# Twelve tiles of the post-attention rows computed inside the attention loop, and expert lists built in chunks of 2, 6 and 8

**Trace summary.** One profiled execution on the slowest core, in us unless ns is written; L12 is line 12 of the kernel. 1 busy time (PEld: TensorE's weight loads), 2 busy tenths in 40 slices (PEclk: granted clock), 3 DMA queues, 4 the chain that ended last, 5 costly groups with the idle time before them and its releaser, 6 DMA issues.

```text
span 446.0 us, 7402 instructions
## 1 busy us (share of the span) xinstructions
PE 337.8 (76%) x2635; PEld 244.8 (55%) x2648; DVE 270.4 (61%) x944; ACT 162.4 (36%) x317; POOL 234.5 (53%) x217
## 2 busy tenths in 40 slices
PE   6977779999998877697977786877676488665710
PEld 2614527778777634465456674656565366454610
DVE  6588978978884889757759779866332211221010
ACT  4241167655553585122324222333232123222300
POOL 4043037646542400000077877788888788887752
PEclk9588669999999969979888879999888976889675
DMA  6428973000000403542112332333333233333321
GB/s 165 120 78 253 290 262 92 3 2 1 1 2 1 127 1 106 140 135 87 49 51 40 49 46 42 47 40 48 49 46 43 46 47 46 47 47 47 46 18 17
DMA packets 39475, 30.96 MB, mean 69 GB/s; under 512 B 7810, under 2 KB 34728, under 8 KB 39440
## 3 DMA queue, kind: packets, MB, share of 16 engines
q1 hardware_dynamic: 27055, 20.82, 15.9%
q0 software_dynamic: 12384, 9.68, 15.3%
HBM read 18.53 MB, written 11.95 MB: 68 GB/s over the span
## 4 chain that ended last, share of the span: by engine, by line
PE 36%; DVE 20%; POOL 20%; issue 13%; DMA 5%; SPq 3%; ACT 3%; POOLq 0%; DVEq 0%; ACTq 0%
POOL out_dram L652 14%; POOL arC L638 6%; DVE arB L1543 5%; PE ps L823 4%; PE ps L834 4%; PE ps L738 4%; PE ps L824 3%; DMA arC<-rows,rowi 3%; PE ps L668 3%; PE ps L1045 3%; PE ps L1055 3%; SPq L535 2%; PE ps L862 2%; DMA out_dram<-arC,toki 1%; DVE oh L1294 1%
## 5 line engine op out<-in xcount | busy, mean ns | idle before, releaser
L652 POOL DMA_INDIRECT out_dram<-arC,toki x64 | 104.5, 1632 | 29.1 <-issue 16.7
L1658 DVE TENSOR_SCALAR arC<-ps,arC 128x128 f32<-128x128 f32 x64 | 19.5, 346 | 96.8 <-PE ps L1055 96.8
L1045 PE MATMUL ps<-arC,arA 128*128 128x256 f32 (+1 forms) x192 | 66.3, 486 | 15.5 <-ACT arC L1253 15.5
L638 POOL DMA_INDIRECT arC<-rows,rowi x64 | 64.2, 1003 | 23.6 <-issue 18.9
L1055 PEld LDWEIGHTS ps<-arA,arC 128*128 128x128 f32 (+1 forms) x384 | 60.9, 236 | 5.7 <-issue 3.0
L1261 ACT ACTIVATE arC<-ps,bup 128x256 f32<-128x256 f32 (+1 forms) x96 | 43.2, 472 | 49.0 <-PE ps L1045 48.7
L1055 PE MATMUL ps<-arA,arC 128*128 128x128 f32 (+1 forms) x384 | 59.6, 316 | 0.8 <-DVE arC L1658 0.8
L1045 PEld LDWEIGHTS ps<-arC,arA 128*128 128x128 f32 (+1 forms) x192 | 37.4, 213 | 30.2 <-ACT arC L1253 23.4
L1253 ACT ACTIVATE arC<-ps 128x256 f32<-128x256 f32 x32 | 12.3, 383 | 86.1 <-PE ps L1032 86.1
L1543 DVE SCALAR_TENSOR_TENSOR arB<-arB,cand 128x288 bf16<-128x288 f32 x84 | 39.2, 517 | 1.0
L1032 PE MATMUL ps<-cf,arC 128*128 128x128 f32 x64 | 14.7, 314 | 29.7 <-DMA arC<-rows,rowi 29.7
(11 more groups left out here) (261 smaller groups left out, 668.7 us busy)
## 6 DMA issues: line engine op xcount, KB each, us to landing
out_dram<-arC SPq DMA_DIRECT2D x16, 256.0 KB, 2.2
arA<-in_w_up SPq DMA_DIRECT2D x1, 1364.0 KB
arA<-in_w_down SPq DMA_DIRECT2D x1, 1360.0 KB
arA<-factors SPq DMA_DIRECT2D x6, 216.0 KB
rows<-arB SPq DMA_DIRECT2D x1, 1024.0 KB
arC<-rows,rowi POOLq DMA_INDIRECT x64, 2.6
out_dram<-arC,toki POOLq DMA_INDIRECT x64
arA<-factors SPq DMA_DIRECT2D x6, 144.0 KB
```

What stands on the lines that cost most here:

```text
L638: pool.indirect_dma_start(xg[:, e % 4, h, :], None, table, bass.IndirectOffsetOnAxis(ap=rowi[:, 2 * e + h:2 * e + h + 1], axis=0))\
L652: pool.indirect_dma_start(out, bass.IndirectOffsetOnAxis(ap=toki[:, 2 * n + h:2 * n + h + 1], axis=0), eo[:, n % 4, h, :], None, compute_o ...
L1045: mm(ps[0:n, 1 + k, 0:CAP], wup[:, e // GS, k * P:k * P + n], xgT[:, e % 2, :], start=True, stop=True).then_inc(up_ready, 1)
```

**Timings so far.**

- time, median of 3 runs: 444.49 us (442.57 to 447.78)
- profiled execution, its own time: 447.79 us
- its span: 446.0 us
- PE busy: 337.8 us (76%)
- DVE busy: 270.4 us (61%)
- POOL busy: 234.5 us (53%)
- ACT busy: 162.4 us (36%)
- share of the chain that ended last: PE / DVE / POOL / issue / DMA: 36% / 20% / 20% / 13% / 5%
- L652 POOL, scatters with add, x64: 104.5 us, 1632 ns each
- L638 POOL, gathers, x64: 64.2 us, 1003 ns each
- L1543 DVE, the search's counts, the 84 of one form: 39.2 us, 517 ns each
- L823 and L824 PE, the context, x256 each: 28.3 us and 27.5 us

**Task.**

```python
h = tok(x, emb_table, proj_w, proj_b)
h = h + attn(layernorm(h), norm_gamma, w_qkv, w_out, out_gamma)
h = h + ffn(layernorm(h), W_router, b_router, W_up, b_up, W_down, b_down)

# attn: q, k, v of 8 heads x 64; q softmax over the head's 64, k softmax over the sequence
context = einsum('bhnd,bhne->bhde', k, v)
out = layer_norm(einsum('bnf,cf->bnc', einsum('bhde,bhnd->bhne', context, q), w_out), out_gamma)

# ffn: 32 experts, 8 groups of 4 share W_up, k = 8192 // 32 = 256 tokens for each expert
Sm = softmax(xf @ W_router + b_router)
G_ek, idx_ek = top_k(Sm.T, k)
act = silu(xf[idx_ek] @ W_up[group] + b_up)
Eout = act @ W_down[expert] + b_down
y = zeros.at[idx_ek].add(G_ek[..., None] * Eout)
```

**Patch.** In the attention's tail: PE makes the h0 rows of 16 tiles in turn 19 of the loop, ahead of `rows_out(14)` (banks 0, 2, 3, 4), and those of the last two tiles behind `rows_out(15)`. DVE makes the attention's scale for tiles 0 to 11 and h1 of tiles 0 to 3 behind the rows of sequence 13, and h1 of tiles 4 to 11 behind those of sequence 14. The scale of the other six tiles and their h1 come after the stats of tiles 0 to 7. The token differences (`g0`) move to turn 6 of the attention loop, the turning of the weights behind the first transposes of h1, and 11 filling matmuls there (`spin(11, 6)`) are dropped. The logits are scaled in four pieces. In the lists: chunks of 2, 6, 8, 8 and 8 experts instead of four of 8; the last four sequences' `token_rows` stand in rounds 12 and 13 of the search instead of one each in rounds 12 and 13 and two behind the marks; the gathers' rows of the first pair are listed ahead of its tokens, and the list of the second pair waits for the second chunk.

```diff
+        BANKS4 = (0, 2, 3, 4, 1)
+        EARLY = 3
+        CHUNKS = ((0, 2), (2, 8), (8, 16), (16, 24), (24, 32))
-        SECOND = {10: 2, 12: 3}
+        SECOND = {10: 3, 12: 4}
-        RANKS, SUMS = (4, 5, 5, 5), (5, 7, 7, 7)
+        RANKS, SUMS = (4, 0, 5, 5, 5), (5, 1, 7, 7, 7)
...
@@ PE, attention
+            def h0_tiles(k):
+
+                i0, n = TILES4[k]
+                for i in range(n):
+                    last = expand(ps[:, BANKS4[k], i * P:(i + 1) * P], i0 + i, HC, HC + D)
+                last.then_inc(h0_again, 1)
...
+                if n == NB + 1:
+                    pe.wait_ge(q_shifted, NB)
+                    pe.wait_ge(k_exp_ready, NB)
+                    pe.wait_ge(u_scaled, NB)
+                    for k in range(4):
+                        h0_tiles(k)
...
-            for k, (i0, n) in enumerate(TILES4):
-                for i in range(n):
-                    last = expand(ps[:, k, i * P:(i + 1) * P], i0 + i, HC, HC + D)
-                last.then_inc(h0_again, 1)
-                if k == 1:
-                    rows_out(B - 1)
+            rows_out(B - 1)
+            h0_tiles(4)
...
-            turn(lambda i0, i1: pxw[:, i0 * EH:i1 * EH], (7, 5))
-            spin(11, 6)
...
+                if k == 2:
+                    pe.wait_ge(weights_spread, 1)
+                    pe.wait_ge(rows_taken, B)
+                    turn(lambda i0, i1: pxw[:, i0 * EH:i1 * EH], (7, 7))
...
@@ PE, search and lists
             for k in range(ROUNDS):
                 total(0, k)
-                if k < ROUNDS - 1:
+                if k < ROUNDS - 3:
                     token_rows(k)
                     spin(4, 4)
+                elif k < ROUNDS - 1:
+                    token_rows(2 * k - ROUNDS + 3)
+                    token_rows(2 * k - ROUNDS + 4)
+                else:
+                    spin(3, 4)
             thresholds(0)
             total(0, ROUNDS)
             marks(0)
-            token_rows(B - 2)
             spin(5, 4)
             ranks(0)
-            token_rows(B - 1)
-            spin(4, 0)
+            spin(3, 3)
             blocks(0)
-            spin(2, 0)
+            spin(3, 3)
...
             slots(0)
+            spin(9, 3)
             ranks(1)
-            spin(8, 0)
+            spin(6, 3)
+            blocks(1)
+            spin(3, 3)
             slots(1)
-            spin(6, 0)
+            spin(3, 3)
...
             gathered(0)
+            spin(2, 3)
             up(0)
             gathered(1)
-            blocks(1)
+            ranks(2)
             down(0)
             for e in range(E):
                 if e + 1 < E:
                     up(e + 1)
+                if e == 0:
+                    blocks(2)
...
@@ ACT
+                if n == NB - 1:
+                    A_(dum2, wrt[:, E:E + 1], ACT.Sqrt)
+                if n == NB:
+                    act.wait_ge(att_var, 1)
+                    A_(rstd[:, 0:4 * EARLY], lnv[:, 0:4 * EARLY], ACT.Sqrt).then_inc(att_std, 1)
...
@@ DVE, attention
+            def h1_rows(k):
+
+                i0, n = TILES4[k]
+                dve.wait_ge(h0_again, k + 1)
+                for i in range(i0, i0 + n):
+                    ins = vec.scalar_tensor_tensor(out=h1[:, i, :], in0=ao[:, i, :], scalar=rstd[:, i:i + 1],
+                                                   in1=ps[:, BANKS4[k], (i - i0) * P:(i - i0 + 1) * P],
+                                                   op0=ALU.mult, op1=ALU.add)
+                ins.then_inc(h1_ready, 1)
...
+                    if b == B - 3:
+                        dve.wait_ge(rows_taken, B - 2)
+                        att_variance(slice(0, 4 * EARLY))
+                        dve.wait_ge(att_std, 1)
+                        done(vec.reciprocal(rstd[:, 0:4 * EARLY], rstd[:, 0:4 * EARLY]))
+                        h1_rows(0)
+                    if b == B - 2:
+                        for k in range(1, EARLY):
+                            h1_rows(k)
...
             done(row_stats(0, 8))
             row_var(slice(0, 8))
+            dve.wait_ge(att_std, 2)
+            done(vec.reciprocal(rstd[:, 4 * EARLY:NB], rstd[:, 4 * EARLY:NB]))
+            for k in range(EARLY, 5):
+                h1_rows(k)
             row_stats(8, 12)
             row_factors(slice(0, 8), 1)
...
+            scaled_logits(0, 1)
+            scaled_logits(1, 2)
             row_factors(slice(8, NB), 2)
             dve.wait_ge(ln2_factors, 2)
...
+            scaled_logits(2, 4)
+            done(scaled_logits(4, 5))
...
@@ DVE, lists
             scanned(0)
-            scanned(1)
             chosen(0)
             firsts(0)
-            steps(0, 4)
-            listed(0)
+            steps(0, 2)
+            listed_rows(0)
+            scanned(1)
+            listed_tokens(0)
+            chosen(1)
+            firsts(1)
+            steps(2, 4)
             listed(1)
-            chosen(1)
+            scanned(2)
             steps(4, 8)
-            firsts(1)
+            chosen(2)
             for e in range(E):
...
                 scaled(e)
+                if e == 0:
+                    firsts(2)
```

More of the change, by code:

```diff
@@ L441, in program, with half_of, cols_of, width_of @@
         TILES4 = [(4 * k, min(4, NB - 4 * k)) for k in range(5)]
+        BANKS4 = (0, 2, 3, 4, 1)
+        EARLY = 3
         TOTALS = (5, 5)
-        SECOND = {10: 2, 12: 3}
+        CHUNKS = ((0, 2), (2, 8), (8, 16), (16, 24), (24, 32))
+        SECOND = {10: 3, 12: 4}
         LISTED = {0: 2, 1: 3, 3: 4, 5: 5, 7: 6, 8: 7, 11: 8} | {e: e // 2 + 3 for e in range(13, E - 6, 2)}
         SPREAD = (4, 5)
-        RANKS, SUMS = (4, 5, 5, 5), (5, 7, 7, 7)
+        RANKS, SUMS = (4, 0, 5, 5, 5), (5, 1, 7, 7, 7)
         MARKS = ((0, 1, 2, 3), (5, 7, 5, 7))
+        def half_of(k):
+            return CHUNKS[k][0] // EH
+        def cols_of(k):
+            e0, e1 = CHUNKS[k]
+            return slice((e0 - EH * half_of(k)) * NTT, (e1 - EH * half_of(k)) * NTT)
+        def width_of(k):
+            return (CHUNKS[k][1] - CHUNKS[k][0]) * NTT
         block = ctx.enter_context(nc.Block())
@@ L866, in _ @@
             pe.wait_ge(q_exp_ready, NB)
-            pe.wait_ge(k_exp_ready, NB)
-            pe.wait_ge(u_scaled, NB)
-            for k, (i0, n) in enumerate(TILES4):
-                for i in range(n):
-                    last = expand(ps[:, k, i * P:(i + 1) * P], i0 + i, HC, HC + D)
-                last.then_inc(h0_again, 1)
-                if k == 1:
-                    rows_out(B - 1)
+            rows_out(B - 1)
+            h0_tiles(4)
             def turn(tile, banks):
+                c = 2 * P if banks[0] == banks[1] else 0
                 for k in range(2):
                     tp(ps[:, banks[0], k * P:(k + 1) * P], tile(8 * k, 8 * k + 8), ident)
-                tp(ps[0:2 * EH, banks[1], 0:P], tile(B, NB), ident).then_inc(pairs_turned, 1)
-            pe.wait_ge(weights_spread, 1)
+                tp(ps[0:2 * EH, banks[1], c:c + P], tile(B, NB), ident).then_inc(pairs_turned, 1)
             pe.wait_ge(context_scaled, B)
-            pe.wait_ge(rows_taken, B)
-            turn(lambda i0, i1: pxw[:, i0 * EH:i1 * EH], (7, 5))
-            spin(11, 6)
             for k in range(6):
@@ L964, in ranks @@
             def ranks(k):
[L966 to L971, removed]
+                c, n = cols_of(k), CHUNKS[k][1] - CHUNKS[k][0]
+                e0 = CHUNKS[k][0] - EH * half_of(k)
+                o = ps[:, RANKS[k], 0:width_of(k)]
+                pe.wait_ge(dve_marks, 2 * half_of(k) + 2)
+                pe.wait_ge(act_marks, 2 * half_of(k) + 2)
+                pe.wait_ge(needs_ready, half_of(k) + 1)
+                if k == 2:
                     pe.wait_ge(blocks_copied, 2)
-                if k >= 2:
-                    pe.wait_ge(pd_ready, k + 1)
+                if k >= 3:
+                    pe.wait_ge(pd_ready, k)
                 mm(o, cbv("tiebig"), eqT[:, c], start=True, stop=False)
                 mm(o, cbv("gtbig"), gtT[:, c], start=False, stop=False)
-                mm(o.rearrange("p (e t) -> p e t", e=8), cbv("onesb")[0:EH],
-                   dneed[:, 8 * (k % 2):8 * (k % 2) + 8].unsqueeze(2).broadcast_to([EH, 8, NTT]), start=False, stop=False)
+                mm(o.rearrange("p (e t) -> p e t", e=n), cbv("onesb")[0:EH],
+                   dneed[:, e0:e0 + n].unsqueeze(2).broadcast_to([EH, n, NTT]), start=False, stop=False)
                 pe.wait_ge(eq_summed, k + 1)
@@ L982, in blocks @@
             def blocks(k):
-                c = slice(k % 2 * 512, k % 2 * 512 + 512)
+                e0, e1 = CHUNKS[k]
+                n = e1 - e0
                 pe.wait_ge(places_ready, k + 1)
-                if k >= 1:
+                if k >= 3:
                     pe.wait_ge(blocks_copied, 2 * k)
[L988 to L991, removed]
+                mm(ps[:, SUMS[k], 0:n], cbv("before"), cq[:, e0:e1], start=True, stop=True)
```

(96 more changed lines are left out.)

7 lines of the change are left out of this document (4 added, 3 removed).

**Forecast.** A serial line of attention, logits, search, first list and first gather, then the expert loop, was taken to set the end. Terms 3.5 + 3.0 - 0.5 = 6 us gave 438.5 us, 8 times in 10 between 434.5 and 443 us.

**Outcome.** Faster: a run takes 1.5% less time than it did.

The kernel takes 439.3 us (437.33 to 439.68, four runs) beside 444.38 us before (442.57 to 447.78, four runs): ratio 0.985, 95% interval 0.9802 to 0.9898, so it is faster by 1.0 to 2.0%. The profiled execution took 439.22 us with a span of 437.4 us; the one before took 447.79 us, 3.4 us above its median, so the two spans differ by more (8.6 us) than the medians (5.1 us). The ratios and their intervals leave out the executions over 1.5% above the fastest of their kernel, while the medians take in all, so a ratio can differ a little from the quotient of two medians.

A forecast was written before the change was run, and what follows sets the result against it.

The forecast's parts named there:

- the loop's start carries the gain: Expert loop, paced by DVE's second search and later POOL's indirect DMAs: its work is unchanged, so only its earlier start counts.
- I take 3.5 us: Attention's tail before the search: 3.16 us of h1, about 0.7 us of token differences, less perhaps 0.4 us; 3.5 us gained.
- perhaps 0.4 us: Attention's tail: cost of two-part scales, split logits and the early handshake, perhaps 0.4 us.
- About 3 us off the first gather: First list: shorter scan and comparison for two experts, token rows no longer before the ranks; about 3 us gained.
- Cost 0.5 us: Expert loop: the second pair's list comes later than the first by more, may hold POOL and cost 0.5 us.
- The way in which it would have ended slower: Loop's start: six-expert chunk holds gathers and DVE's second search beyond both gains, clock falling from 0.82; 448 us, slower chance 0.06.

**Why the prediction was right, and which of its terms were not.**

The forecast was 438.5 us, with 434.5 to 443 us as the range and 0.74 for faster by over 1%; the kernel took 439.3 us. The direction, the size and the view that the loop's start carries the gain held. The sum came out by terms that were off against each other, and one was missing: forecast were 3.5 + 3.0 - 0.5 = 6.0 us, and the pair of traces gives 1.6 + 3.6 + 4.3 - 2.6 = 6.9 us. That the time came within 0.8 us of the forecast is in part luck. With 11 narrow matmuls added to the kernel after, which undid most of the unforeseen term, the ratio was 0.9908 (0.9863 to 0.9953), at the edge of the 1% that was forecast.

**The main cause of the measured outcome.** The stretch from the last attention rows to the first expert's gather is serial, and it fell from 77.49 us to 67.92 us: 1.6 us ahead of the search (h1 made earlier), 3.6 us in it (a load of PE's instructions no longer met the first output write) and 4.3 us behind it (a shorter first list, nothing but filling matmuls ahead of it, and a clock that held). The loop from the first gather to the last scatter took 2.6 us more, so 6.9 us of it are left in this pair of traces. The medians differ by 5.1 us, the ratio's interval allows 4.5 to 8.8 us. With all edits up to the logits alone (the attention part) the ratio was 0.9896, with all edits of the search's token rows and the lists alone (the list part) 0.995, and the product is that of the whole change, 0.985.

**"I take 3.5 us" for the attention part: this step failed in its size.** The step summed 3.16 us of h1 and 0.7 us of token differences taken off DVE, less 0.4 us for the splits. It measured 1.6 us (1.7 us with that part alone). The removed DVE work was right: h1 left behind the last rows fell from 4.74 to 1.64 us. What the sum of "perhaps 0.4 us" for the splits missed, by the traces: the second scale's tiny operation on six numbers took 1.03 us where its 18-number form took 0.18 us; DVE waited 0.77 us for ACT's second standard deviation, which stands behind four normalizations on ACT; the wait around the exponential grew from 0.75 to 1.01 us. DVE had hardly a break in that stretch before, but that didn't make it the only limit: ACT and PE stood close behind it. In the kernel after, with 11 filling matmuls gone, PE's clock was at 0.50 from 152 to 160 us and its remaining 18 ran for 6.4 us (5.8 us before), until 162.87 us, while DVE had the probabilities at 162.38 us; the chain that ended last stands on PE from 151.0 to 163.2 us.

**The search: the step that is missing.** The forecast took it as unchanged. It fell from 41.50 to 37.87 us. A 16 KB load of PE's instructions used to take 1.47 us of one DMA engine just when the first output write was queued. The write landed after 3.78 us instead of 2.35 us, PE stood 2.19 us instead of 0.85 us, and its clock fell to 0.50 for about two rounds. In all five traces in which the packet met this write, the write landed 1.56 to 1.59 us after the packet's end. The landing explains 1.4 us of the 3.6 us, the slower matmuls behind it the other 2.2 us. Dropping only the 11 filling matmuls from the kernel before moved the load and gave 37.77 us; adding 11 narrow matmuls to the kernel after brought the load back and gave 40.27 us. The early h1 isn't what shortened the search: the place of PE's later instructions is. What this alone is worth in the total is only bounded: without the 11 filling matmuls the kernel before stood at 0.9997 (0.995 to 1.0045), as the stretch up to the first count took 1.55 us more there, with PE at 0.50 in most of it. That the slow engine's share delays the whole write fits the Trainium skill, "DMA: Bandwidth & Descriptors", section "Why a DMA increments its semaphore by 16 and not by 1": a DMA's parts run on up to 16 engines that finish independently, and only the full count means that everything has landed. The Trainium skill, "Runtime: NRT & Kernel Launch", section "Instruction fetch mechanics", says that instructions are refilled in 16 KiB blocks of 256; the 21 packets of 0.34 MB in all agree. It calls the cost of a block's edge mostly hidden; here PE was not seen waiting for its instructions, but a data transfer was delayed by them.

**"About 3 us off the first gather" for the list part: right in the mechanism, and it measured 4.3 us.** With this part alone it was 3.0 us. Moving the token rows alone gave 1.0 us to the gather and 1.0 us more to the first expert's result; the chunk of two, with the new order of the lists, gave the other 2.0 us. In the whole change it is 1.3 us more than alone: five filling matmuls between marks and ranks took 1.09 us at a granted clock of 1.00, where with the list part alone four of them took 1.91 us at about half the clock. The clock stayed at 1.00 through this stretch in the kernel after alone; in the kernel before it was at 0.50 from 213 to 215 us, and with 11 narrow matmuls added to the kernel after it fell too and the stretch took 10.72 us. Why it held there is open, so about 1 us of the 4.3 us isn't the lists' own.

**"Cost 0.5 us" for the second pair's later list: borne out at the loop's start, open behind it.** The first scatter followed the first gather after 12.2 to 12.3 us in all three traces with the new lists, where it took 11.8 to 11.9 us with the old ones: 0.4 to 0.5 us. The whole loop took 218.0 us in the kernel after and 215.4 us before. Of that 2.6 us, 1.5 us had built up by the 17th of 64 scatters, about where the second search ends, and 2.0 us by the 25th (94.7 us behind the first gather, 92.7 us before). But the same lists, with 11 narrow matmuls added ahead of the logits, took 216.4 us, and the old lists took 215.4 to 216.6 us in four traces. So no run ties the other 2 us to the lists.

**The way in which it would have ended slower** (the six-expert chunk holds the gathers by more than both terms give) did not come about: the third expert's gather started 5.9 us behind the first, 5.6 us before, and the granted clock in the loop's first 57 us was 0.88 where it had been 0.82.

**What to carry to other kernels.**

A filling matmul does two things: it keeps PE's clock up, and it moves all later instructions of PE in its stream, and with them the 16 KB loads that share the DMA engines with data. When a stretch that a change doesn't touch gets clearly shorter or longer, and does so in every trace, look there for an instruction packet beside a transfer that someone waits for, and test it with a few narrow matmuls before crediting the change. In a serial set-up of several engines, removing work from the busiest one pays only down to the next one: here 3.1 us of DVE work, and 1.6 us of time. And cut the first chunk of a list to what the first consumer needs; two experts instead of eight, listed with the gathers' rows first, brought 2 us.

**What the runs showed of the hardware that was not expected.**

- A 16 KB instruction packet takes 0.92 to 1.75 us of one DMA engine. An output write of 256 KB that it met at its start landed in 3.15 to 4.49 us instead of 2.29 to 2.35 us, each time 1.56 to 1.59 us after the packet's end (five traces; the packets ended 1.59 to 2.90 us behind the write's issue). So the packet's end and not its length sets the landing.
- A stand of PE of 0.51 to 0.85 us in the search left the granted clock at 1.00 in all three traces that had it; one of 1.66 to 2.89 us was followed by 0.50 (1.2 GHz) in all five others, for one round of the search after the shortest and about two after the others. That agrees in direction with the Trainium skill, "TensorE: Matmul & The Clock Gate", section "HAM oscillation — how this bites in real kernels", where a wait for a DMA sends the clock down and the next matmuls start at the lower level.
- DVE's operation on 128x6 numbers took 1.03 us in the kernel after, and 1.02 us with the attention part alone and in the kernel after with 11 narrow matmuls more. Each time it ended within 0.03 us of a 128x512 operation of POOL that had begun before it; the form on 128x18 numbers in the kernel before, with no POOL operation beside it, took 0.18 us. POOL's timeline of the kernel after:

```profile
146.01 1.16 POOL L635 TENSOR_TENSOR arB<-arA,arC 128x512 f32<-128x512 f32 x1 [2.48 <-ACT arC L1224]
```

  It began at 146.17 us and ended at 147.20 us, POOL's at 147.17 us. The Trainium skill, "SBUF — State Buffer", section "SBUF: two separate sides", says that the port pair which these two engines share is an exclusive lock, held for the whole instruction, when DVE runs in a two-port mode or reads two inputs from SBUF. The three coincidences agree with it if this operation ran in such a mode, which no trace here shows, and no run took POOL's operation away.
- The same program reached its last attention rows at 145.69 us in one execution and at 141.10 us in another: the difference between these two executions lies ahead of the change (4.6 us) and in the loop (0.9 us), hardly in the 77.5 us between.
